# First loads of a fused recurrent and ternary layer on eight cores: x from GpSimd's queue, first weights in four long-row transfers, second Wf tile cast first

## What was changed

- The 16 loads of x are issued by GpSimd, one after the other, with no wait between them.
- The host lays the first tile's weights out anew as `w0[4, 128, 1536]`: quarter q holds 512 columns of Wf, Wi and Wg side by side, so that a quarter is one load of 128 rows of 6 KB. SP issues the four ahead of everything, then the three constants.
- SP waits for chunk 11 of x before the loads of Wf's tile 1, and for chunk 15 before those of Wg's tile 1.
- VectorE casts Wf's tile 1 right behind the chunks of x, ahead of tile 0's A. From tile 1 on the order is as before.
- ScalarE's wait for the constants moves from ahead of the first weight casts to behind them.

```diff
+    w0 = nc.dram_tensor("w0", [4, 128, 1536], F32, kind="ExternalInput").ap()
-        W0 = [at(f"W0{j}", [128, D], F32, r2 + 73728 + 8192 * j) for j in range(3)]
+        W0 = [at(f"W0{q}", [128, 1536], F32, r2 + 73728 + 6144 * q) for q in range(4)]
...
         def sync_program(sync):
+            for q in range(4):
+                sync.dma_start(out=W0[q][:], in_=w0[q]).then_inc(w_first[q], 16)
             sync.dma_start(out=IDB[:], in_=idb_in[:, :]).then_inc(cin, 16)
             sync.dma_start(out=IDF[:], in_=idf_in[:, :]).then_inc(cin, 16)
             sync.dma_start(out=WN[:], in_=wn_in[:, :]).then_inc(cin, 16)
-            for q in range(4):
-                for j, src in enumerate((wf, wi, wg)):
-                    sync.dma_start(out=W0[j][:, 512 * q:512 * q + 512],
-                                   in_=src[0, :, 512 * q:512 * q + 512]
-                                   ).then_inc(w_first[q], 16)
-                for c in range(4 * q, 4 * q + 4):
-                    sync.dma_start(out=XS[:, c * TW:(c + 1) * TW],
-                                   in_=xt[c]).then_inc(x_in[c], 16)
...
             for e in range(NC_):
                 if e + 1 < NC_:
+                    if e == 0:
+                        sync.wait_ge(x_in[NC_ - 5], 16)
                     for h in range(2):
                         stage(L_F[e + 1, h], wf[e + 1, :, cols(h)])
+                    if e == 0:
+                        sync.wait_ge(x_in[NC_ - 1], 16)
                     for h in range(2):
                         stage(L_G[e + 1, h], wg[e + 1, :, cols(h)])
...
+        def gpsimd_program(gpsimd):
+            for c in range(NC_):
+                gpsimd.dma_start(out=XS[:, c * TW:(c + 1) * TW], in_=xt[c]).then_inc(x_in[c], 16)
...
+            cast(L_F, 1, 0, pe_f)
             for e in range(NC_):
                 vector.wait_ge(s_th, e + 1)
                 vector.tensor_scalar(A[:], TH[:], 0.5, 0.5, ALU.mult,
                                      ALU.add).then_inc(v_a, 1)
-                if e + 1 < NC_:
+                if 1 <= e < NC_ - 1:
                     cast(L_F, e + 1, 0, pe_f)
...
             scalar.preload_act_table_set("silu_and_others")
-            scalar.wait_ge(cin, 48)
             for q in range(4):
-                scalar.wait_ge(w_first[q], 48)
+                scalar.wait_ge(w_first[q], 16)
                 for j in range(3):
                     scalar.copy(WT[0][j][:, 512 * q:512 * q + 512],
-                                W0[j][:, 512 * q:512 * q + 512]).then_inc(s_c0, 1)
+                                W0[q][:, 512 * j:512 * j + 512]).then_inc(s_c0, 1)
+            scalar.wait_ge(cin, 48)
...
+            blk.gpsimd(gpsimd_program)
...
+    shared["w0"] = np.ascontiguousarray(
+        np.stack([shared[n][0].reshape(128, 4, 512) for n in ("wf", "wi", "wg")], axis=2)
+        .transpose(1, 0, 2, 3).reshape(4, 128, 1536))
```

## The computation

```python
i, f, g = x @ Wi.T, x @ Wf.T, x @ Wg.T
a = sigmoid(f)
b = silu(i) * (1 - a)
h = linear_scan(a, b)                  # h[t] = a[t] * h[t-1] + b[t], along the tokens
xg = h * silu(g)
y = xg * rsqrt(mean(xg**2) + 1e-5) * w_norm
x = layernorm(x + y @ Wo.T)
q = activation_quant(rms_norm(x))      # 8 bit values, ternary weights sign(W)
x = layernorm(x + (silu(q @ sign(W_g).T) * (q @ sign(W_u).T)) @ sign(W_d).T)
```

## Where the time went without the edit

| | us |
|---|---|
| median of 3 runs | 1776.6 |
| the profiled execution, as a run | 1776.13 |
| its span on the slowest core (core 5) | 1774.6 |
| spans of all cores | 1766.5 to 1774.6 |
| TensorE busy | 1718.8 |
| VectorE busy | 1018.1 |
| ScalarE busy | 751.0 |
| granted TensorE clock, mean | 0.991 |

### Its profile

The page is one execution under the profiler, slowest core; times in us unless marked ns, Lnnn a source line. Parts: engine busy times, 40 slices in busy tenths (PEclk is TensorE's granted clock), DMA queues, the critical chain, the costliest instruction groups (busy, mean ns, idle before and its releaser), DMA issues.

```text
span 1774.6 us, 24541 instructions; the slowest of 8 cores (1766.5 to 1774.6 us)
## 1 busy us (share of the span) xinstructions
PE 1718.8 (97%) x8368; PEld 794.6 (45%) x8368; DVE 1018.1 (57%) x1275; ACT 751.0 (42%) x905; POOL 0.2 (0%) x4
## 2 busy tenths in 40 slices
PE   3899999999999999999999999999999999999997
PEld 1344444444444444444444444444444444444443
DVE  1343344435887754665575566566557556755677
ACT  1333333332346632660562275066237507614733
POOL 0000000000000000000000000000000000000000
PEclk9899999999999999999999999999999999999999
DMA  8665555551345842770584287067338607824723
GB/s 225 209 223 187 183 186 187 186 174 60 99 151 158 279 133 60 237 244 30 177 262 131 72 247 252 1 215 244 110 95 255 220 1 236 261 74 137 241 88 152
DMA packets 81049, 296.36 MB, mean 167 GB/s; under 512 B 9248, under 2 KB 9376, under 8 KB 80032
## 3 DMA queue, kind: packets, MB, share of 16 engines
q1 hardware_dynamic: 80928, 294.79, 52.9%
HBM read 286.37 MB, written 8.39 MB: 166 GB/s over the span
## 4 chain that ended last, share of the span: by engine, by line
PE 82%; DMA 6%; DVE 4%; issue 3%; ACT 2%; SPq 2%; DVEq 0%; ACTq 0%
PE PS L500 32%; PE PS L547 22%; PE PS L413 6%; PE PS L370 6%; PE PS L368 6%; PE PS L376 3%; PE PS L374 3%; DMA STG<-fu 3%; DMA STG<-fg 2%; ACT A L913 2%; PE PS L366 2%; PE PS L484 1%; DMA XS<-xt 1%; DVE X L839 1%; SPq L285 1%
## 5 line engine op out<-in xcount | busy, mean ns | idle before, releaser
L547 PE MATMUL PS<-WD,P 128*128 128x512 fp8e4 x2048 | 443.9, 379 | 1.3 <-issue 0.2
L547 PEld LDWEIGHTS PS<-WD,P 128*128 128x128 bf16 x2048 | 199.6, 98 | 245.7 <-issue 6.9
L839 DVE SCALAR_TENSOR_TENSOR X<-PS,RS,X 128x512 f32<-128x512 f32 x256 | 191.7, 749 | 193.7 <-PE PS L547 193.2
L913 ACT ACTIVATE A<-STG 128x1024 fp8e4<-128x1024 f32 x256 | 265.5, 1049 | 59.9 <-DMA STG<-fu 31.7
L500 PE MATMUL PS<-XQ,A 128*128 128x512 f16 x992 | 234.3, 379 | 6.4 <-DVE P L813 6.4
L500 PE MATMUL PS<-XQ,S 128*128 128x512 f16 x992 | 234.3, 379 | 0.3 <-DVE XQ L772 0.3
L500 PE MATMUL PS<-BT,A 128*128 128x512 f16 x992 | 234.2, 379 | 0.0
L980 ACT COPY PS<-PS 128x512 f32<-128x512 f32 x62 | 35.6, 575 | 404.1 <-PE PS L500 404.1
L370 PE MATMUL PS<-XB,WT 128*128 128x512 bf16 x512 | 198.8, 388 | 0.0
L368 PE MATMUL PS<-XB,WT 128*128 128x512 bf16 x512 | 198.7, 388 | 0.0
L500 PEld LDWEIGHTS PS<-XQ,A 128*128 128x128 fp8e4 x992 | 96.2, 98 | 125.9 <-issue 11.7
(11 more groups left out here) (91 smaller groups left out, 1380.7 us busy)
## 6 DMA issues: line engine op xcount, KB each, us to landing
STG<-fg SPq DMA_DIRECT2D x128, 512.0 KB, 5.6
STG<-fu SPq DMA_DIRECT2D x128, 512.0 KB, 5.8
STG<-fd SPq DMA_DIRECT2D x128, 512.0 KB, 5.7
STG<-wo SPq DMA_DIRECT2D x32, 512.0 KB, 7.8
STG<-wf SPq DMA_DIRECT2D x30, 512.0 KB, 6.5
STG<-wg SPq DMA_DIRECT2D x30, 512.0 KB, 8.2
STG<-wi SPq DMA_DIRECT2D x30, 512.0 KB, 5.9
XS<-xt SPq DMA_DIRECT2D x16, 576.0 KB, 20.1
```

Of the source, the lines that this page charges most:

```text
L547: return tensor.matmul(bank(5 + m % 3), P[:, k * T + 128 * t:k * T + 128 * t + 128], WD[:, k * D + 512 * o:k * D + 512 * o + 512], start=( ...
L839: vector.scalar_tensor_tensor(x2_part(t, o), bank(5 + m % 3), RS[:, t:t + 1], x2_part(t, o), ALU.mult, ALU.add).then_inc(v_acc, 1)
L913: scalar.activation(dst, STG[load % SLOTS][:], AF.Sign, saturate=False).then_inc(s_free, 1)
```

## Forecast, written ahead of the run

TensorE is full behind 75 us, so loading at the start, slowed by short weight rows, sets the end. Last cast 16.4 us earlier plus 2.6 at the tile boundary gives 19.0: 1776.6 to 1757.6, range 1751.5 to 1770.

## On the chip

Change in run time: -0.73%.

The changed kernel takes 1762.65 and 1763.97 us beside 1776.77 us before: a ratio of 0.9927, interval 0.9910 to 0.9943, or some 13 us less. Two further executions of it, disturbed on one die, took 1946 and 1964 us and are left out, as such executions are throughout, so that a median over all four says nothing about the change. The profiled execution took 1763.97 us with a span of 1762.4 us.

A forecast was written before the change was run, and what follows sets the result against it.

The forecast's parts named there:

- weights that gain half: First weight loads: engines lag partly whatever the rows, so the weights gain 6.9 us; time 1764.5, chance 0.12.
- (a): Gaps ahead of x's groups: long weight rows at x's pace shrink three gaps by 13.7 us (0 to 15).
- (b): Start: weights issued ahead of the small loads, first cast at 10.0 instead of 17.08, gain 7.1 us (6.2 to 10.5).
- (c): Last four chunks of x: Wf's second tile, 1.05 MB, comes in among them, costing 2.8 us (0 to 2.8).
- (d): x issued from GpSimd's queue: one chunk's step lost as the queue starts, 1.6 us; bounds a 1.6 gain to 12.2 loss.
- (e): Last cast of x to Tanh of tile 0: kept at 3.32 us (2.2 to 4.5), so no gain.
- (f): Boundary of tiles 0 and 1: Wi's pass starts 10.3 us after Tanh instead of 12.93, gain 2.6 (-0.2 to 3.1).
- The forecast's check: Head loads: 13.64 MB from 1.1 to 44.7 us would need 313 GB/s, beside 321 in the best window.
- Rival 1: Loading x: VectorE's casts hold up GpSimd's descriptors for the full 12.2 us; gain 8.4, time 1768.2, chance 0.12.
- rival 3: Loading x: GpSimd's issue paces x, at 4.0 us per transfer 6.3 us slower, time 1782.9, chance 0.06.
- Rival 2: Head loads: DMA engines lag whatever the weights' rows; in full 0.4 us slower, 1777.0, chance 0.10.
- the arms of the forecast: Tile boundary after Tanh: Wf's pass ends at +9.2 us, the Silu, scan and Wi casts chain at +9.8.

The follow-up runs named there:

- x on SP: Changed kernel with x issued by SP again, one long-row weight load then four chunks of x, four times, GpSimd idle: ratio 0.9902.
- Wf behind chunk 15: Changed kernel with both of SP's waits on chunk 15, so Wf's second tile is asked for after the last chunk: ratio 0.9928.
- two hardware queues: Changed kernel with x's 16 chunks issued by SP and the four weight loads by ScalarE, waits as changed: ratio 0.9910.
- long rows alone: Kernel before with only the first weights changed, to four loads of 6 KB rows in their old place in SP's queue: ratio 0.9901.

## Looking back

### Why the prediction came out as it did

Forecast 1757.6 with 1751.5 to 1770; measured 1763.3 in the mean of two. The direction held, and so did the cause, the rows of the first weights; the gain was 13 us, not 19.0. That the time lies in the range is in part luck. The forecast's own bounds ended at 1762.5. Beyond them the range was there for two rivals: GpSimd held up by the casts, which didn't happen, and weights that gain half, 6.9 us, which the measured 8.8 is near in size, though not for the rival's reason. By its steps, on the means of the cores:

| step | forecast | measured | from |
|---|---|---|---|
| (a) weights | 13.7 | 8.8 | first to last cast, 43.9 before, 35.1 with x on SP |
| (b) start | 7.1 | 6.5 | first cast, 15.6 before, 9.1 with x on SP |
| (c) Wf among the last chunks | -2.8 | -3.5 | Wf behind chunk 15 |
| (d) GpSimd | -1.6 | -0.7 | two hardware queues |
| last cast | 16.4 | 11.1 | 59.5 to 48.4 |
| (e) last cast to Tanh | 0 | 1.9 | 3.6 to 1.7 |
| (f) boundary | 2.6 | 0.4 | 12.9 to 12.5 |
| behind it | 0 | -0.6 | 1694.4 to 1695.0 |
| sum | 19.0 | 12.8 | mean span |

**(a)** failed by size, and is the largest miss. "I take x's pace" used the 1.59 us inside a group of the kernel before. On the same core 5 the gaps shrank by 12.3 us, near the 13.7, but each chunk then took 1.80 us, which gave 2.5 back. In the earlier trace rows the best window had 321 GB/s, and the kernels with quick weights hold 321 to 327: that, not 371, was the pace of all loads together. Part of x's higher pace before shows in its own rows: one took 207 ns in the mean of the cores, and takes 224 with long rows alone, which would be 356 and 329 GB/s with 16 engines always busy. The rest is argued, not shown: with some engines late, a group's landings are spaced by the late engines alone, while the others already work on what follows. The forecast's check had the right number, 321, beside its own 313 from 1.1 us on, and the first 5 us, which moved 139 GB/s, make part of the difference.

**(b)** came out with x on SP's queue: 9.1 us in the mean for the forecast's 10.0. But the forecast started from core 5's 17.08, the latest start of all cores. In the changed kernel itself the first cast came at 12.7 to 14.1 us, as GpSimd's queue starts late.

**(c), (d)** right in sign, together -4.2 for -4.4. The split was not: a byte of Wf cost more than at x's pace, and GpSimd's late start hardly reached the last chunk. Rival 1 and rival 3 fell with GpSimd's 0.53 us per issue: all is issued by 10.0 us, ahead of the first cast, and it never paces x. Rival 2, weights slow whatever their rows, fell too.

**(e)** was kept at 3.32 and is 1.65 on core 0. Before, the clock was at half for a part of the last group of x: 0.83 from 55 to 65 us is 3.4 us at the lower level, in which 1.7 us of work were lost, and TensorE was that far behind at the last cast. With short pauses the clock stays up (core 0, after):

```profile
47.00:50.50 3.50, 2.32 (x13) 1.06 (x14) 1.67 (x4) 0.01 (x1) 0.00 (x0) 1.00 0.27 93
```

**(f)** failed at one term: "late by 0 to 3.3 ... I take 0.5". ScalarE waited 3.77 + 0.17 us on core 0, and 2.7 in the mean of the cores. The second Wg was there at 56.60, 7.8 us after chunk 15's cast began: with the issue of 0.8 us this is 7 us to land, near the far end of the bounds of the earlier trace rows. The forecast wanted it 5.4 us behind the cast, so that 2.4 us of the wait are the landing; most of the rest is what (e) had gained, since Tanh came 1.7 us sooner behind chunk 15 and Wg no sooner. TensorE paused 4.53 us, and behind the pause the clock was at half (0.50 in 65 to 70). That an edit meant to protect x makes its own wait was in the sum, but priced from the wrong end. With the wait gone the boundary is 9.8 in the mean, as the arms of the forecast said. The early Wf cast, meant for 2 us, shortened an arm that didn't bind in the changed kernel.

Of the signs that the prediction named, ScalarE's casts of group 3 (20.68 us on core 0), Wf's pass 1.3 us behind Tanh and a full TensorE behind 75 us came true. The first cast near 10 and the last at 43 to 47 (it is 47.1 to 49.5) did not, and Wi's pass came at +10 to +11 on one core only (+10.5 to +14.0 over all).

### What to carry to other kernels

Where loads are the bound, look first at how the rows of one load lie in HBM: laying the first weights, 2 KB of each 8 KB row, end to end brought the last cast of x 12 us earlier out of 60, and lengthening their rows about one more. The 4 KB rows of the later weights, cut from rows of the same length, were nearly as quick as whole ones. A wait that holds back later loads to protect earlier ones needs its own price: here it protected nothing measurable and Wi's pass came 3 us later for it (62.6 against 59.6). Take the pace of a transfer from a stretch in which all engines are busy with it, not from the spacing of landings behind a slow one.

### What the runs showed of the hardware

- 2 KB rows cut from 8 KB rows: 106 to 143 GB/s, as an estimate from the gaps of the casts. The same 2 KB rows end to end: some 330 GB/s, in the same place of the same queue. A row took 84 ns in the median in both, but 179 and 113 ns in the mean.
- GpSimd issues a load of 576 KB in 0.53 us, 0.87 us beside VectorE's copies from fp32 to bf16. Its first row moved 4 us later than SP's (6.2 against 2.1 us), and its first chunk was cast 4 us later (12.9 against 9.0), with the weights on another queue in both.
- One queue or two, the loads of the start move 321 to 327 GB/s in the windows above from 15 us on, with all eight cores loading.
